# Two gated attention and expert layers on one core: the experts as two passes over the units, batches 0 to 3 and then 4 to 7, with the work of neighbouring stages written between their steps

## The chip, the cores and the metric

The kernel runs on one core of a Trainium2 chip. Its engines are TensorE (PE; its weight loads are shown as PEld), VectorE (DVE), ScalarE (ACT), GpSimd (POOL) and SyncE (SP, which here issues every DMA). Each works through its own instructions in program order and waits on semaphores. The metric is the device time of one execution in microseconds.

## The reference, cut to what matters

Eight batches of 100 query tokens of width 128 go through two layers. Each layer is a cross attention over 1444 context rows (16 heads of width 8) and then a mixture of experts, both added to the stream behind a gate.

```python
x = x + jnp.tanh(g_xattn[0]) * _L0_xattn_ref(_layernorm(x), ctx_1024, ctx_1024, ..., mask)
x = x + jnp.tanh(g_ffn[0]) * _L0_ffn_ref(_layernorm(x), ...)
x = x + jnp.tanh(g_xattn[1]) * _L1_xattn_ref(_layernorm(x), ctx_1024, ctx_1024, ctxb_2048x8, ...)
x = x + jnp.tanh(g_ffn[1]) * _L1_ffn_ref(_layernorm(x), ...)
# layer 0 experts: 64 experts in 8 groups, best 4 groups, best 8 experts; an expert takes 128 tokens in order
scores = sigmoid(x @ gate_weight.T); w = scores[topk] / (sum + 1e-20) * 2.5; kept where pos < 128
out = segment_sum(w * (silu(x @ w1[e].T) * (x @ w3[e].T)) @ w2[e].T) + shared(x)
# layer 1 experts: softmax over 8 experts, best 2
y = einsum('tei,ehi,te->th', silu(x @ gate_w[e].T) * (x @ up_w[e].T), down_w, w_te)
```

## The kernel before

**Attention.** Layer l works batch after batch, each in 12 slots, one for each tile of 121 keys. A slot holds four score products (L1157, and L1161 for the mask in layer 0), four exponentials on ACT (L845), the products with the values (L1178), and a "quad" of products into `pm` (L1127) whose maximum DVE takes (L427, L430, L434): the row maxima of the next batch are found a batch ahead. `beside(b, t)` adds keys (L1092), values (L1105) and the projected output of the batch before. Keys are kept as a high and a low part (`khi`, `klo`), which SP stacks into `kst` by 12 DMAs a batch.

**Experts.** Two experts of layer 0 make a unit of 128 rows: 33 units with the shared expert, 22 in layer 1. Every unit multiplies all 800 tokens, as two halves of 400 columns. `gate_up` runs, for each half, three products for the gate and three for the up part (L1266: high weights, low weights, low tokens), ACT takes the silu (L929), DVE multiplies (`prod`, L543), POOL weighs each row by its token's routing weight (`weigh`, L769; the weights come back from DRAM, `routing`, broadcast into `wb` by SP), and `down` (L1284) sums into two banks of `pm`. ACT and DVE split each unit's weights once into a high and a low part (L921, L531). Rings of 4 buffers hold `wts`, `wb` and the split weights.

**Between the stages** the order is written by hand. After attention 0: the last batch is projected and normed with a square root on ACT (L817), turned, routed for batches 6 and 7 (batches 0 to 5 are routed beside the last batch: `PARTS`), the ranks within each expert are counted for all 8 batches (L1342), the weights turned (L1321), copied, written to DRAM, read back, and only then does `weigh` run. After the experts, the sum is copied, turned and added, then comes the norm of all tokens, the queries, the first keys (L1044) and values, twelve quads of maxima of batch 0 with the keys of batch 1 between them, and then the first scores of attention 1.

```python
            attention(0)
            turn(1, "b")
            logits(0, "b")
            experts(0, opening=True)
```

## Time and profile before

| what | us |
|---|---|
| median of 2 runs (1026.64 to 1029.04) | 1027.84 |
| the profiled execution | 1028.09 |
| its span, first to last instruction | 1026.3 |
| busy: PE, DVE, ACT, POOL | 915.4, 664.0, 526.2, 279.0 |
| mean granted TensorE clock | 0.901 |

A busy PE here means that a matmul was in flight; the busy times say little of where time can be had. The stages are to be read one by one: attention 0 ends at 404.4 us of the span, `down` of the first unit starts at 436.3, the sum of the experts is closed at 552.6, the first scores of attention 1 come at 605.9, its last values end at 918.1, the second experts run from 942.4 to 1018.3.

### The profile page before, as it was taken

Reading aid. Unit: us, or ns where it says so; the run is one execution under the profiler, and the core shown is the slowest. Engines: PE = TensorE matmul, PEld = TensorE weight load, DVE = VectorE, ACT = ScalarE, POOL = GpSimd, SP = SyncE. Lnnn points to the kernel's source line nnn. Section 1 sums busy time; section 2 is a strip of 40 time slices with the busy share of each in tenths; the row PEclk is TensorE's granted clock in tenths of the full one; section 3 lists DMA queues with packets and bytes.
Section 4 is the critical chain, followed back from the end, with each engine's and each line's share of the span. In section 5 each row is a group of like instructions: output and inputs, shape, how many; then the busy total and the mean of one; then the engine's idle time right before and its main releaser. Section 6 shows DMA issues by size and latency. Waiting matters only on the chain.

```text
span 1026.3 us, 24023 instructions
## 1 busy us (share of the span) xinstructions
PE 915.4 (89%) x9702; PEld 616.3 (60%) x9702; DVE 664.0 (65%) x1312; ACT 526.2 (51%) x1104; POOL 279.0 (27%) x274
## 2 busy tenths in 40 slices
...
## 3 DMA queue, kind: packets, MB, share of 16 engines
...
HBM read 47.35 MB, written 0.65 MB: 47 GB/s over the span
## 4 chain that ended last, share of the span: by engine, by line
PE 79%; DVE 10%; ACT 6%; DMA 2%; issue 2%; POOL 0%; SPq 0%; POOLq 0%; DVEq 0%; ACTq 0%
PE ps L1157 21%; PE po L1178 16%; PE pm L1127 9%; PE pm L1284 7%; PE ps L1266 5%; PE pm L1266 5%; ACT probs L845 5%; PE ps L1161 4%; PE pc L1092 4%; PE pc L1105 4%; DVE mx_part L427 3%; DVE junk L430 2%; PE pc L1193 1%; DMA wb<-routing 1%; DMA ctxT<-in_ctxT 1%
## 5 line engine op out<-in xcount | busy, mean ns | idle before, releaser
L845 ACT ACTIVATE probs<-ps 121x400 f32<-121x400 f32 (+1 forms) x768 | 357.0, 503 | 213.8 <-PE ps L1161 125.2
L1157 PE MATMUL ps<-qst,kst 128*121 128x400 f32 (+3 forms) x768 | 320.4, 464 | 31.1 <-ACT probs L845 30.3
L427 DVE TENSOR_REDUCE mx_part<-pm 100x2 f32<-100x964 f32 x192 | 213.6, 1158 | 64.2 <-PE pm L1127 64.1
L1157 PEld LDWEIGHTS ps<-qst,kst 128*121 128x121 f32 (+3 forms) x768 | 142.9, 191 | 147.8 <-ACT probs L845 91.9
L1178 PE MATMUL po<-probs,vaug 121*32 121x100 f32 x6144 | 181.7, 262 | 1.3 <-ACT probs L845 1.3
L430 DVE CUSTOM_DVE_ANT_0 junk<-pm,negq 100x964 bf16<-100x964 f32 x128 | 143.7, 1158 | 52.0 <-PE pm L1127 51.8
L1178 PEld LDWEIGHTS po<-probs,vaug 121*32 121x32 f32 x6144 | 137.1, 114 | 55.6 <-ACT probs L845 32.2
L1127 PE MATMUL pm<-khi,qbd 32*100 32x482 f32 x768 | 131.2, 487 | 24.0 <-DVE mx_part L427 12.9
L769 POOL TENSOR_TENSOR tmpf<-vaug,wb 128x400 f32<-128x400 f32 x55 | 61.4, 1117 | 214.0 <-DMA wb<-routing 143.1
L543 DVE TENSOR_TENSOR vaug<-pm,tmpf 128x400 f32<-128x400 f32 x110 | 62.4, 573 | 84.8 <-PE pm L1266 67.1
L1161 PE MATMUL ps<-negT,ident_b 121*121 121x276 bf16 (+1 forms) x384 | 112.0, 292 | 0.0
L929 ACT ACTIVATE tmpf<-ps 128x400 f32<-128x400 f32 x110 | 55.2, 505 | 97.6 <-PE ps L1266 97.6
L1127 PEld LDWEIGHTS pm<-khi,qbd 32*100 32x100 f32 x768 | 47.4, 173 | 91.8 <-issue 32.8
L1266 PE MATMUL ps<-qsel,qst 128*128 128x400 f32 x330 | 98.5, 409 | 1.6 <-DVE qst L531 0.9
L434 DVE CUSTOM_DVE_ANT_0 junk<-pm,negq 100x482 bf16<-100x482 f32 x128 | 76.7, 655 | 22.6 <-PE pm L1127 22.6
L712 POOL TENSOR_TENSOR vaug<-vraw,early 121x512 f32<-121x512 f32 x24 | 26.9, 1121 | 220.1 <-ACT vraw L869 215.6
L1266 PE MATMUL pm<-qsel,qst 128*128 128x400 f32 x330 | 80.6, 353 | 0.0
L696 POOL TENSOR_TENSOR qst<-qsel,early 96x400 fp32r<-96x400 f32 x64 | 52.7, 855 | 87.2 <-PE po L1178 70.4
L1266 PEld LDWEIGHTS ps<-qsel,qst 128*128 128x128 f32 x330 | 64.8, 201 | 18.2 <-DVE qst L531 2.0
L712 POOL TENSOR_TENSOR vraw<-vraw,late 121x512 f32<-121x512 f32 x24 | 26.5, 1105 | 174.7 <-ACT vraw L869 174.5
L1266 PEld LDWEIGHTS pm<-qsel,qst 128*128 128x128 f32 x330 | 63.5, 197 | 0.1
L769 POOL TENSOR_TENSOR t<-vaug,wb 128x400 f32<-128x400 f32 x55 | 61.4, 1115 | 0.6 <-PE pm L1284 0.6
...
## 6 DMA issues: line engine op xcount, KB each, us to landing
kst<-khi SPq DMA_DIRECT2D x128, 180.5 KB, 3.8
wb<-routing SPq DMA_DIRECT2D x102, 200.0 KB, 3.6
...
kst<-klo SPq DMA_DIRECT2D x64, 180.5 KB, 3.9
...
kst<-kst SPq DMA_DIRECT2D x7, 180.5 KB, 3.7
...
```

What stands on the lines that cost most here:

```text
L427: ins = nc.vector.tensor_reduce(parts[:, 2 * i:2 * i + 2, j, x], bank, AX, ALU.max)
L430: ins = nc.vector.tensor_tensor_reduce(junk[:, i], bank, mask, 1.0, -3e38, ALU.add, ALU.max, parts[:, x + i, j, 0:1])
L434: ins = nc.vector.tensor_tensor_reduce(junk[:, i, g % 2, :], pm[0:S, g, 0:MAX_W], negq[:, NK - MAX_W:NK], 1.0, -3e38, ALU.add, ALU.max, pa ...
L543: nc.vector.tensor_tensor(tu[v], pm[:, 2 + v, 0:HALF], sg[v], ALU.mult)\
L769: nc.gpsimd.tensor_tensor(hw[v], tu[v], wb[slot][:, v * HALF:(v + 1) * HALF], ALU.mult).then_inc(m["weighted"], 1)
L845: nc.scalar.activation(probs[t % 2][0:r, g * GQ:(g + 1) * GQ], ps[0:r, n % 2, 0:GQ], ACT.Exp, scale=SCALE).then_inc(s["probs_ready"], 1)
L1127: mm = nc.tensor.matmul(pm[0:S, bank, 0:MAX_W], qbd[b % 2][rows, j * S:(j + 1) * S], khi[b % 2][rows, lo:lo + MAX_W], start=True, stop=Tru ...
L1157: mm = nc.tensor.matmul(ps[0:r, n % 2, 0:GQ], kst[b % 2][0:rows, g, t * KEY_TILE:t * KEY_TILE + r], qst[b % 2][0:rows, g * GQ:(g + 1) * GQ ...
L1161: mm = nc.tensor.matmul(ps[0:r, n % 2, 0:GQ].rearrange("p (j q) -> p j q", q=S)[:, :, MASK_ROWS:S], ident_b[0:r, 0:r], negT[0:r, t, MASK_R ...
L1178: mm = nc.tensor.matmul(po[32 * j:32 * j + 32, g * S:(g + 1) * S], vaug[b % 2][0:r, t, 9 * h:9 * h + 32], probs[t % 2][0:r, h * S:(h + 1) ...
L1266: mm = nc.tensor.matmul(dst, w, x, start=(k == 0), stop=(k == 2))
L1284: nc.tensor.matmul(pm[:, v, 0:HALF], wts[slot][:, 2, :], hw[v], start=False, stop=False, skip_group_check=True).then_inc(m["down_done"], 1)
```

## The change

The experts no longer run all tokens through a unit at a time. `experts(l)` now counts n from 0 to 2 x units - 1: first all units for the tokens of batches 0 to 3 (part "a"), then all units again for batches 4 to 7 (part "b"). A step n has one half's `gate_up(n)`, `down(n - 2)` (`LAG`), and whatever `beside_half(l, n)` puts there. A unit's weights are loaded, and split, once for each part; rings are 7 (`wts`), 5 (`wb`), 3 (split) and 3 (`hw`) deep.

Part "a" is normed at the end of batch 6, and turned, routed and ranked beside batch 7. The last batch's output, and norm, routing and ranks of part "b", go between the steps of pass a. From step 30 of layer 0 on, the keys and values of batches 0 and 1 of layer 1, then output, norm and queries of part "a", and 4 of the 12 first quads go between the steps; part "b" of these goes beside batch 0 of attention 1. The norms between stages no longer use ACT's square root but an integer start and three Newton rounds on DVE. The last output leaves in two halves.

```diff
-RING = 4
+W_RING, SPLIT_RING, WB_RING, H_RING = 7, 3, 5, 3
+LAG = 2
...
-PARTS = {"a": (0, 6), "b": (6, 8)}
-TURN_SLOT, LOGITS_SLOT = 4, 6
+PARTS = {"a": (0, HB), "b": (HB, B)}
+TURN_SLOT, LOGITS_SLOT, ROUTER_SLOT, RANKS_SLOT, ACROSS_SLOT = 0, 2, [3, 5], 7, 9
+STATS_AT, NORM_AT, TURN_AT, SPLIT_AT, LOGITS_AT, ROUTER_AT = 3, 4, 7, 8, 9, 10
+ROUTE_AT, RANKS_AT = [11, 11], 18
+ACROSS_AT = [20, 16]
+SCRATCH_AT = [22, 17]
+EARLY_K = [UNITS0 - 3, UNITS0 - 2, UNITS0 - 1, UNITS0 + 1, UNITS0 + 2, UNITS0 + 4]
+EARLY_V = [UNITS0, UNITS0 + 3, UNITS0 + 6, UNITS0 + 9, UNITS0 + 13, UNITS0 + 17]
+FIRST_OUT, FIRST_TURN, FIRST_QUERIES = 3, 10, 12
+FIRST_MAX, MAX_STEP, EARLY_PAIRS = UNITS0 + 16, 2, 8
+EARLY_QBD, EARLY_QST, EARLY_QSEL, EARLY_KST = [UNITS0 + 14, UNITS0 + 18], UNITS0 + 20, UNITS0 + 14, [UNITS0 + 3, UNITS0 + 20]
+LAST_OUT_SLOT, LAST_TURN_SLOT, LAST_QUERIES_SLOT = 1, 8, 9
...
+def inverse_roots(part):
+    b0, b1 = PARTS[part]
+    v, r, f = var[:, b0:b1], rstd[:, b0:b1], fix[:, b0:b1]
     several(nc.vector.bn_aggr(mv[:, b, :], stats[:, b, :]) for b in range(b0, b1))
-    v, r, f = var[:, b0:b1], rstd[:, b0:b1], fix[:, b0:b1]
-    step(nc.vector.tensor_scalar(v, mv[:, b0:b1, 1], EPS, None, ALU.add), f"var{p}{part}")
-    dve.wait_ge(act_done, ACT_MARK[f"root{p}{part}"])
-    step(nc.vector.reciprocal(r, r))
-    step(nc.vector.tensor_tensor(f, r, r, ALU.mult))
...
+    step(nc.vector.tensor_scalar(f.bitcast(I32), v.bitcast(I32), 1, None, ALU.arith_shift_right))
+    step(nc.vector.tensor_scalar(r.bitcast(I32), f.bitcast(I32), -1.0, float(ROOT_SEED), ALU.mult, ALU.add))
+    for _ in range(3):
+        step(nc.vector.tensor_tensor(f, r, r, ALU.mult))
+        step(nc.vector.scalar_tensor_tensor(f, f, -0.5, v, ALU.mult, ALU.mult))
+        step(nc.vector.scalar_tensor_tensor(r, f, 1.5, r, ALU.add, ALU.mult))
...
+def prod(l, n):
+    m = M[l]
+    dve.wait_ge(m["silu_done"], n + 1)
+    dve.wait_ge(m["up_ready"], n + 1)
+    if n >= 2:
+        dve.wait_ge(m["weighted"], n - 1)
+    nc.vector.tensor_tensor(tu[n % 2], up_bank[n % 2][:, 0:HALF], sg[n % 2], ALU.mult).then_inc(m["prod_done"], 1)
...
+def rest_of_half(l, n):
+    if n == 0:
+        normalise_last(l)
+    if n == 1:
+        take_back_last(l)
+    if n == 2:
+        add_out_last(l)
+    if n == STATS_AT:
+        token_stats([B - 1])
+        inverse_roots("b")
+    if n == NORM_AT:
+        normalised(range(HB, B), f"xn{2 * l + 1}b")
+    if n == SPLIT_AT:
+        split_tokens(l, "b")
+    r = n - ROUTE_AT[l]
+    if l == 0:
+        if r == 0:
+            route0_groups("b")
+        if 1 <= r < 3:
+            route0_maxima("b", (r - 1) * 2 * NG, r * 2 * NG)
+        if r == 3:
+            route0_best("b")
+        if r == 5:
+            route0_chosen("b")
+        if r == 7:
+            weights0("b")
+        if n == RANKS_AT + 1:
+            weights0_kept("b")
+    else:
+        if n == LOGITS_AT + 1:
+            route1_logits("b")
+        if r == 1:
...
+def first_half(n):
+    k = n - UNITS0
+    for i in range(6):
+        if n == EARLY_K[i] + 1:
+            early_k_low(i // 3, i % 3)
+    if k == FIRST_OUT + 1:
+        moe_out(0, "a")
+    if k == FIRST_OUT + 2:
+        token_stats(range(0, HB))
+    if k == FIRST_OUT + 3:
+        inverse_roots("a")
+    if k == FIRST_OUT + 5:
+        normalised(range(0, HB), "xn2a")
+    if k == FIRST_QUERIES + 1:
+        queries1("a")
+    p = (n - FIRST_MAX) // MAX_STEP
+    if n >= FIRST_MAX and (n - FIRST_MAX) % MAX_STEP == 0 and p < EARLY_PAIRS:
+        early_max(p)
 def experts(l):
-    m = M[l]
...
+    for n in range(2 * units):
+        prod(l, n)
+        if n + 2 < 2 * units:
+            weights_low(l, n + 2)
+        rest_of_half(l, n)
+        if l == 0:
...
+def beside_half(l, n):
+    last_out(l, n)
+    if n == TURN_AT:
+        turn(2 * l + 1, "b")
+    if n == LOGITS_AT:
+        pe.wait_ge(A[l]["tail_step"], B * TAIL)
+        logits(l, "b")
+    if n == RANKS_AT and l == 0:
+        ranks("b")
+    if n == ACROSS_AT[l]:
+        weights_across(l, "b")
+    if n == UNITS[l] + FIRST_OUT:
+        sum_out(l, "a")
+    if l == 0:
+        for i in range(6):
+            if n == EARLY_K[i]:
+                if i >= 1:
+                    pe.wait_ge(A[1]["klo_ready"], i)
+                if sum(at < n for at in EARLY_V):
+                    pe.wait_ge(A[1]["vraw_ready"], sum(at < n for at in EARLY_V))
+                early_k(i // 3, i % 3)
+            if n == EARLY_V[i]:
+                pe.wait_ge(A[1]["klo_ready"], sum(at < n for at in EARLY_K))
+                if i >= 1:
+                    pe.wait_ge(A[1]["vraw_ready"], i)
+                early_v(i // 3, i % 3)
+        if n == UNITS0 + FIRST_TURN:
+            turn(2, "a")
+        if n == UNITS0 + FIRST_QUERIES:
+            queries1("a")
+        p = (n - FIRST_MAX) // MAX_STEP
+        if n >= FIRST_MAX and (n - FIRST_MAX) % MAX_STEP == 0 and p < EARLY_PAIRS:
+            early_max(p)
...
-    def gate_up(u, slot):
-        pe.wait_ge(m["w_low"], u + 1)
-        for v in range(2):
-            cols = slice(v * HALF, (v + 1) * HALF)
-            if not (isinstance(u, int) and u == 0):
...
-    def down(u, slot):
-        for v in range(2):
-            pe.wait_ge(m["weighted"], u * 2 + (v + 1))
-            nc.tensor.matmul(pm[:, v, 0:HALF], wts[slot][:, 2, :], hw[v], start=False, stop=False,
-                             skip_group_check=True).then_inc(m["down_done"], 1)
...
-    for v in range(2):
-        nc.tensor.matmul(pm[:, v, 0:HALF], zero_b[:, 0:128], zero_b[:, 0:HALF], start=True, stop=False,
...
+    def gate_up(n):
+        v, slot = n // units, n % SPLIT_RING
+        pe.wait_ge(m["w_low"], n + 1)
+        if n % units == 0:
+            pe.wait_ge(dve_done, marks[f"tokens{l}{'ab'[v]}"])
+        if n >= 2:
+            pe.wait_ge(m["silu_done"], n - 1)
+        product(gate_bank[n % 2][:, 0:HALF], w_hi[slot][:, 0, :], w_lo[slot][:, 0, :], x_hi[v], x_lo[v])\
+            .then_inc(m["gate_ready"], 1)
+        if n >= 2:
+            pe.wait_ge(m["prod_done"], n - 1)
+        product(up_bank[n % 2][:, 0:HALF], w_hi[slot][:, 1, :], w_lo[slot][:, 1, :], x_hi[v], x_lo[v])\
+            .then_inc(m["up_ready"], 1)
+    def zeros(v, start):
...
+    def down(n):
+        v = n // units
+        if n % units == 0:
+            zeros(v, True)
+        pe.wait_ge(m["weighted"], n + 1)
+        nc.tensor.matmul(sum_bank[v][:, 0:HALF], wts[n % W_RING][:, 2, :], hw[n % H_RING], start=False, stop=False,
+                         skip_group_check=True).then_inc(m["down_done"], 1)
+        if n % units == units - 1:
+            step(zeros(v, False), f"moe_sum{l}{'ab'[v]}")
+    for n in range(2 * units):
+        gate_up(n)
+        if n >= LAG:
+            down(n - LAG)
+        beside_half(l, n)
+    for n in range(2 * units - LAG, 2 * units):
+        down(n)
...
+    for n in range(2 * units):
+        if n + W_RING < 2 * units:
+            weights(n + W_RING)
+        if n == SCRATCH_AT[l]:
+            rows_out("b")
+        if n + WB_RING < 2 * units:
+            spread(n + WB_RING)
+        if l == 0:
+            if n == SCRATCH_AT[0]:
+                context(1, 0, 0)
+                context(1, 1, 1)
+            for b in range(2):
+                for g in range(G):
+                    if n == EARLY_KST[b] + g:
+                        sp.wait_ge(A[1]["klo_ready"], b * 3 + 3)
+                        stack_part(b, g)
+            for i, (part, tile, mark) in enumerate(((0, qhi, "qhi1a"), (1, qhi, "qhi1a"), (2, qlo, "q_ready1a"))):
+                if n == EARLY_QSEL + i:
```

On TensorE at the end of attention 0, the program before has, from the last product with the values on:

```order
L1178 MATMUL po<-probs1,vaug1 32x100 x16
L1193 MATMUL pc<-early,oraw 100x128 x4
L1198 MATMUL pc<-early,onorm 128x100
L1202 MATMUL pc<-late,onormT 100x128
L1065 MATMUL ps<-early,xn 128x100 x2
L1074 MATMUL pm<-late,xnT 100x64 x2
L1266 MATMUL ps<-qsel,qst0 128x400 x3
```

and the changed one (L1611 is `gate_up`, L1526 the turning of the last output):

```order
L1426 MATMUL po<-probs1,vaug1 32x100 x16
L1611 MATMUL ps<-qsel,w_hi0 128x400
L1611 MATMUL ps<-qsel,w_lo0 128x400
L1611 MATMUL ps<-qsel,w_hi0 128x400
L1611 MATMUL pm<-qsel,w_hi0 128x400
L1611 MATMUL pm<-qsel,w_lo0 128x400
L1611 MATMUL pm<-qsel,w_hi0 128x400
L1526 MATMUL pc<-early,oraw 100x128 x4
```

The last batch's output (L1193, now L1526) moves behind the first gate and up products, and the products of the other half leave this place.

On TensorE at the start of layer 1, the program before has the sum's turning (L1313), keys, norm and queries of all tokens, values and quads in a row:

```order
L1313 MATMUL ps<-early,vaug0 100x128 x8
L1044 MATMUL pc<-ctxT0,late 128x482
L1044 MATMUL pm<-ctxT0,late 128x482
L1044 MATMUL pm<-ctxT0,late 128x480
L1030 MATMUL ps<-early,xn 128x100 x8
L1036 MATMUL ps<-xnT,late 128x400 x2
L1052 MATMUL pm<-late,ctxT0 121x128 x8
L1052 MATMUL po<-late,ctxT0 121x128 x4
L1127 MATMUL pm<-khi0,qbd0 100x482 x8
L1092 MATMUL pc<-ctxT1,late 128x482
```

and the changed one has, in steps 31 and 32 of the experts of layer 0 (L1640 is `down`, L1543 a chunk of the keys of batch 0):

```order
L1611 MATMUL pm<-qsel,w_hi1 128x400
L1640 MATMUL pm<-oraw,wts1 128x400
L1543 MATMUL pc<-ctxT0,late 128x482
L1611 MATMUL ps<-qsel,w_hi2 128x400
L1611 MATMUL ps<-qsel,w_lo2 128x400
L1611 MATMUL ps<-qsel,w_hi2 128x400
L1611 MATMUL pm<-qsel,w_hi2 128x400
```

Each chunk of keys now stands behind a whole step of the experts, and all pass through the one bank `pc`.

On VectorE at the routing of the last batches, the program before has the two weight splits and then the routing alone:

```order
L585 TENSOR_SCALAR ctxT0<-ctxT1 100x128
L586 RECIPROCAL ctxT1<-ctxT0 100x128
L587 TENSOR_TENSOR ctxT0<-ctxT1,late 100x128
L588 MAX vaug0<-ctxT0 100x8 x16
L589 TENSOR_TENSOR gsc<-vaug0 100x16
L618 TENSOR_TENSOR xn<-gsc 100x128
```

and the changed one has, from step 11 on, `prod` (L659) and a split (L648) ahead of each piece of it:

```order
L659 TENSOR_TENSOR qlo<-pm,tmpf 128x400
L648 TENSOR_TENSOR w_lo1<-wts6,w_hi1 128x256
L767 TENSOR_SCALAR ctxT0<-ctxT1 100x256
L768 RECIPROCAL ctxT1<-ctxT0 100x256
L769 TENSOR_TENSOR ctxT0<-ctxT1,late 100x256
L659 TENSOR_TENSOR qhi<-pm,tmpf 128x400
L648 TENSOR_TENSOR w_lo2<-wts0,w_hi2 128x256
L775 MAX klo1<-ctxT0 100x8 x16
L659 TENSOR_TENSOR qlo<-pm,tmpf 128x400
```

The pieces stand in the engine's one queue between the `prod` of one step and of the next.

## Rows read from the trace of the kernel before

**Rows 1.** One line a stage of the run: busy time (instructions) by engine, clock, DMA share, GB/s.

```profile
404.40:436.30 31.90, 16.79 (x83) 13.91 (x83) 15.78 (x66) 9.15 (x16) 1.07 (x2) 0.58 0.16 41
436.30:552.60 116.30, 114.92 (x506) 93.35 (x506) 57.81 (x94) 42.14 (x91) 70.86 (x65) 0.98 0.59 170
552.60:605.90 53.30, 33.23 (x114) 14.94 (x114) 45.70 (x72) 10.56 (x16) 19.42 (x19) 0.63 0.53 121
605.90:918.10 312.20, 295.32 (x4062) 188.56 (x4062) 210.21 (x247) 209.09 (x442) 68.68 (x71) 0.92 0.26 59
918.10:942.40 24.30, 13.10 (x47) 10.45 (x47) 11.09 (x35) 9.16 (x16) 1.04 (x2) 0.64 0.14 39
942.40:1018.30 75.90, 75.23 (x329) 60.77 (x330) 36.44 (x61) 27.42 (x58) 47.55 (x43) 0.98 0.53 154
1018.30:1026.30 8.00, 1.44 (x11) 0.83 (x8) 1.50 (x2) 0.83 (x1) 0.00 (x0) 0.85 0.19 51
```

**Rows 2.** The chain that ended last, in order of time, one round of the experts: start us, us, what.

```profile
463.10 1.34 PE pm L1284 x4
466.61 1.34 PE pm L1284 x4
```

**Rows 3.** Groups of instructions in the first expert stage, 436.3 to 552.6 us.

```profile
L769 POOL TENSOR_TENSOR t<-vaug,wb 128x400 f32<-128x400 f32 x33 | 37.0, 1123 | 0.3 <-PE pm L1284 0.3
L543 DVE TENSOR_TENSOR vaug<-pm,tmpf 128x400 f32<-128x400 f32 x64 | 36.3, 573 | 46.9 <-PE pm L1266 38.6 <-POOL tmpf L769 7.9 <-POOL t L769 0.4
L531 DVE TENSOR_TENSOR qst<-wts,qst 128x256 fp32r<-128x256 f32 x30 | 22.1, 737 | 15.8 <-ACT qst L921 15.2
```

**Rows 4.** Timeline of two engines there: start us, us, engine, line, operation [idle before].

```profile
460.35 0.43 DVE L531 TENSOR_TENSOR qst<-wts,qst 128x256 fp32r<-128x256 f32 x1
470.97 1.05 POOL L769 TENSOR_TENSOR tmpf<-vaug,wb 128x400 f32<-128x400 f32 x1 [1.37 <-PE pm L1284]
471.13 1.17 DVE L531 TENSOR_TENSOR qst<-wts,qst 128x256 fp32r<-128x256 f32 x1 [0.34 <-ACT qst L921]
```

**Rows 5.** The chain that ended last, between attention 0 and the experts.

```profile
409.50 0.18 DVE rstd L338
412.13 1.28 ACT L833
413.42 0.29 ACT ctxT L833
420.44 3.34 PE pc L1342 x36
```

**Rows 6.** The chain that ended last, from experts 0 into attention 1.

```profile
571.05 2.25 DVE mx_part L427 x2
590.06 0.62 DVE klo L414
605.86 0.63 PE ps L1157
632.63 0.81 PE pc L1092 x2
638.97 0.88 PE pc L1105 x8
```

**Rows 7.** Busy time in two stretches of routing: batches 0 to 5, batches 6 and 7.

```profile
389.50:403.90 14.40, 12.57 (x221) 8.21 (x224) 13.82 (x80) 8.87 (x20) 0.00 (x0) 1.00 0.01 2
413.70:420.40 6.70, 3.54 (x12) 3.18 (x12) 6.17 (x36) 2.29 (x3) 0.00 (x0) 0.75 0.00 1
```

**Rows 8.** DMA issues: out<-in, count, size, median us to landing.

```profile
kst<-khi SPq DMA_DIRECT2D x128, 180.5 KB, 3.8
wb<-routing SPq DMA_DIRECT2D x102, 200.0 KB, 3.6
```

**Rows 9.** Busy time and clock: first scores of attention 1, and its last batch.

```profile
605.90:631.40 25.50, 24.20 (x204) 13.49 (x204) 13.20 (x13) 10.99 (x23) 0.00 (x0) 0.50 0.00 1
877.00:918.10 41.10, 36.42 (x453) 24.79 (x453) 4.94 (x17) 23.78 (x51) 0.00 (x0) 0.67 0.01 2
```

More of the change, by code:

```diff
@@ L50 @@
 EPS = 1e-5
+ROOT_SEED = 0x5f3759df
 TOK = B * S
@@ L112, in experts_of, with spread_landed @@
     cut = min(I1 * (e + 1) - lo, 128)
-    return [(0, cut, e), (cut, 128, e + 1)] if cut < 128 else [(0, 64, e), (64, 128, e)]
+    return [(0, cut, e), (cut, 128, e + 1)] if cut < 128 else [(0, 128, e)]
+def spread_landed(l, n):
+    return 16 * sum(len(experts_of(k % UNITS1)) if l else 1 for k in range(n % WB_RING, n + 1, WB_RING))
 def landed(n, slot, ring, each):
@@ new lines, in split_tokens, with route0_of @@
+                v = b0 // HB
+                dve.wait_ge(act_done, ACT_MARK[f"xnT{2 * l + 1}{part}"])
+                step(nc.vector.tensor_copy(x_hi[v], xnT[:, cols]))
+                step(nc.vector.tensor_tensor(x_lo[v], xnT[:, cols], x_hi[v], ALU.subtract), f"tokens{l}{part}")
+            r3 = lambda ap: ap.rearrange("p (b e) -> p b e", e=E0)
+            def route0_of(part):
+                b0, b1 = PARTS[part]
+                return b0, b1 - b0, slice(b0 * E0, b1 * E0), slice(b0 * NG, b1 * NG)
@@ new lines, in route1_of, with route1_logits @@
+            def route1_of(part):
+                b0, b1 = PARTS[part]
+                return [rt[0][:, k * 64 + b0 * E1:k * 64 + b1 * E1] for k in range(3)] + [rsum[:, b0:b1], b0]
+            def route1_logits(part):
+                lg, ex, sl, total, b0 = route1_of(part)
+                raw = e3(logits_bank[part][0:S, 0:HB * E1])
+                dve.wait_ge(pe_done, PE_MARK[f"logits1{part}"])
+                step(nc.vector.tensor_reduce(total, raw, AX, ALU.max))
+                step(nc.vector.tensor_tensor(e3(lg), raw, total.unsqueeze(2).broadcast_to([100, HB, E1]), ALU.subtract),
+                     f"logits_sub{part}")
@@ L1334, in _ @@
             attention(0)
-            turn(1, "b")
-            logits(0, "b")
-            experts(0, opening=True)
-            pe.wait_ge(dve_done, marks["chosenb"])
-            for b in range(B):
-                for c in range(b + 1):
-                    mm = nc.tensor.matmul(pc[0:S, b * E0:(b + 1) * E0], (before_b[:] if c == b else ones_b[0:S, 0:S]),
-                                          rsel_b[:, c, :], start=(c == 0), stop=(c == b))
-            step(mm, "ranks")
-            weights_across(0, E0)
             experts(0)
-            first_k(1)
-            transpose_tokens(2)
-            queries(1)
-            first_v(1)
             attention(1)
-            turn(3, "b")
-            logits(1, "b")
-            experts(1, opening=True)
-            weights_across(1, E1)
             experts(1)
+            sum_out(1, "b")
         @block.sync
@@ L1414, in attention @@
                 context(l, 2, 0)
-                stack(l, 1, 1)
+                if l == 0:
+                    stack(l, 1, 1)
                 row(l, 0)
+                if l == 0:
+                    shared_rows()
                 context(l, 3, 1)
                 row(l, 1)
+                if l == 1:
+                    for part, tile, mark in ((0, qhi, "qhi1b"), (1, qhi, "qhi1b"), (2, qlo, "q_ready1b")):
+                        sp.wait_ge(dve_done, marks[mark])
+                        queries_out(1, part, tile, slice(HALF, TOK))
                 for b in range(2, B):
```

897 lines of the change are left out of this document (507 added, 390 removed), and 3 rows, old and new, of the table PE_STEPS.

## The prediction

> **What bounds the kernel now.** I first read one line a stage [rows 1]. In the first expert stage TensorE (PE) is busy 114.92 of 116.30 us at 0.98 of its clock: it is the bound there, and in the second one too (75.23 of 75.90). The chain that ended last repeats PE's four-product steps 3.51 us apart, one unit of 128 rows for all tokens [rows 2], so half a unit costs 1.757 us. The other engines have slack: VectorE (DVE) 57.81, ScalarE (ACT) 42.14, GpSimd (POOL) 70.86. Between the stages it is otherwise: the 31.90 us behind attention 0 hold 16.79 us of PE at 0.58 of its clock, the 53.30 behind the first experts 33.23 at 0.63, the 24.30 before the second 13.10 at 0.64, the last 8.00 only 1.44. Those four stretches are 117.5 us in which PE waits in turn for norm, routing, ranks, copies and DMA. The chain names the links: a table load on ACT, small steps on DVE, ranks at half clock [rows 5], quads of maxima, low parts of the keys [rows 6].
>
> By stages, the time before is: attention 0 to 404.4; gap and experts 148.2; to the first scores 53.3; attention 1 312.2; gap and experts 100.2; end 8.0; together 1026.3, and 1.8 outside the span make the execution's 1028.1. The median of the runs is 0.3 us below, so nothing is corrected. What a measurement of this kernel can tell from no change is about 2%, 1007.3 to 1048.4.
>
> **Attention 0.** In its last batch the routing goes from six batches to four, and the ranks of part a (about half of 3.34 us [rows 5]), their turning, casts and a copy join it. Routing six batches kept DVE busy 13.82 of 14.40 us at the stage's end, two batches 6.17 of 6.70 [rows 7]; four are by line between them 10. What leaves and what comes nearly cancel: end at 403.9, bounds -2.6 (two table loads of 1.28 gone [rows 5]) to +2.
>
> **Experts of layer 0.** The gap behind attention 0 goes as a stage. 66 steps of 1.757 are 116.0, no less than before, since each half step has the same seven products; loading and splitting each unit twice is work of DMA, ACT and DVE only. What was in the gaps must now go through PE between these steps. Side products: ranks at most 26/36 of 3.34 = 2.4 [rows 5]; six chunks of keys at 0.81 = 4.9, six of values at 0.88 = 5.3, both at full clock [rows 6]; the rest (last output, turnings, logits, sum, queries, sixteen products of four quads) an estimate of 8: the gap's 16.79 us are 9.7 at full clock [rows 1], about half of it ranks and products of the first unit that are counted already, and a sixth of the 20.9 (33.23 at 0.63) of the next gap. Together 21.
>
> Stalls are the open cost, since no row shows a step of experts beside such work. The engines wait in program order: a piece on DVE stands ahead of the next `prod`, and `gate_up` two steps later waits for that `prod`. One DVE step of spare is what LAG and two banks give; a piece costs what exceeds it.
> - Norm of part b, n = 3 and 4: eleven dependent steps of 0.18 [rows 5] are 2.0 us, with `prod` 0.57 and the split: about 2 lost.
> - Two table loads of 1.28 on ACT for the router's exponential and back: 2.6, half of it hidden by the two banks: 0.5 to 1.
> - Routing, steps 11 to 19: 10 from [rows 7] and 2.2 for the weights, 12.2 on DVE. Nine steps also need `prod` 0.57 and a split each. The split takes 0.43 free, but 1.17 when a POOL multiply of 1.05 runs, as it ends just when that ends [rows 4]; the mean is 0.737 with `weigh` at 1.123 [rows 3]. So nine steps cost 9 x 1.0 at the least + 12.2 + 2 for such waits = 23.2, against 9 x 1.757 = 15.8: 7.5 lost.
> - Copies, rows to DRAM and the contexts in SP's queue ahead of `spread`: 3, covered in part by five `wb` buffers.
> - Keys, n = 30 to 37: all chunks use one bank, so a chunk waits until DVE has taken the one before. When chunks stand in successive steps a cycle goes `gate_up` 1.07 (six products at full clock, an estimate from the seventh's share), `prod` 0.57, split 0.43, `klo` 0.62, chunk 0.81 and hand-overs 0.2 = 3.7 against 1.757 + 0.81 = 2.57: 1.13 in five steps, 0.4 in two: 6.5.
> - Norm and queries of part a 2; DMA of the key stacks and query selections, n = 47 to 56, 3; values on POOL 1; fill at the end 1.3.
>
> Together 27, bounds 10 (each piece fits into the slack that [rows 1] show on DVE) and 45 (next part). 116 + 21 + 27 = 164 against 148.2.
>
> **To the first scores.** Eight of the twelve quads remain, each 2.25 us of DVE [rows 6]: 18.0; the first score product 0.63, and 4.5 for the last bank's closing, copy and rest: 23.1 against 53.3. This is the largest gain, 30.2 us. If the keys were not ready it would be lost: one stack of 180.5 KB lands 3.8 us after issue [rows 8], and the steps of issue lie ten and more steps ahead.
>
> **Attention 1.** Batch 0 takes in sum, norm and queries of part b and gives up three value chunks of 0.88 [rows 6]; its first 25.5 us run at 0.50 of the clock already and hold 24.20 us of PE [rows 9]. +1, and -0.5 in batch 7, where routing is ahead: 312.7, bounds 309 to 318.
>
> **Experts of layer 1 and the end.** 44 x 1.757 = 77.3, side products 3.5 (a sixth of layer 0's 21; no keys, values or ranks), stalls 10.8: start at half clock 3.5 (batch 7 ran at 0.67 [rows 9]), norm 2, routing 2.5, tables 0.5, queue 1, end 1.3. That is 91.6 against 100.2. Of the last 8.0 half the sum's work is already done: 6.6.
>
> **The sum.** 403.9 + 164 + 23.1 + 312.7 + 91.6 + 6.6 = 1001.9, and 1.8 outside: 1004.
>
> A rule of the Trainium skill weighs against this in one place. [Rows 5] show ACT's 1.28 us load, and ACT's next work starts 0.01 us behind it. The Trainium skill ("ScalarE: Activation LUTs", What ACT_TABLE_LOAD costs) has a drain of about 1.38 us beside the load, 2.66 for a switch of function table. By the rows two switches in an expert stage cost 2.6 us of ACT, by the page 5.3; the sum would come to about 1007 by the page. No such drain is to be seen here, and I keep the rows.
>
> **Rivals.**
> *The side work hides.* For it: DVE, ACT and POOL idle 45 to 74 us of the first expert stage [rows 1], and the two banks let a late `prod` be made up only if PE waits less than a step. Then stalls fall from 27 to 10 and from 10.8 to 5: 1004 - 17 - 5.8 = 981; with less in the attention as well, 972.
>
> *The clock falls inside the experts.* Place: the routing steps 11 to 19, the keys 30 to 37, the starts of both stages, where PE now works 1.757 us and then waits. For it: in batch 7 of attention 1 PE was busy 36.42 of 41.10 us and had 0.67 of its clock [rows 9], while in the experts with 114.92 of 116.30 it had 0.98 [rows 1]; both gaps have 0.58 to 0.64. Against it: in routing of six batches PE was busy 12.57 of 14.40 and had 1.00 [rows 7]. Price: at half clock a step is 3.51 instead of 1.757. DVE hides part of that in the routing: nine steps lose about 0.9 more each, 8; the keys' cycle goes from 3.7 to 5.9, seven times 2.2 = 15; the two starts 10. Together 33: 1037, slower than before. It decides from the point where about fourteen steps more (24 / 1.757) run at half clock with nothing to hide it. The Trainium skill ("TensorE: Matmul & The Clock Gate", HAM oscillation) has this as a rule: bursts of products with waits between them each start at half rate. By that rule this rival would be the forecast, 1037; the rows go both ways.
>
> *The weights don't arrive.* Each half step now loads what a whole one did: a weight tile of about 192 KB and a `wb` of 200.0 KB [rows 8] in 1.757 us are 228 GB/s. Before, the stage moved 170 GB/s with DMA engines busy 0.59 of the time [rows 1], so the bound is 170 / 0.59 = 288, and a broadcast of `wb` lands in 3.6 us with five in flight. If 170 were all that it can do, 26.5 MB for 66 steps and some 5.7 MB of stacks and contexts take 189 us, 25 more than the sum, and layer 1 twelve more: 1041.
>
> *It doesn't do what it says*: part a's weights come too late for the first `down`, because ranks and copies at the end of batch 7 wait; then 10 us of the gap return: 1014, inside the forecast's own range.
>
> **How the numbers follow.** The forecast 1004, 990 to 1016, has 0.55, with the last rival in it; hidden side work 0.22 (970 to 990); the clock 0.14 (1016 to 1045); DMA 0.09 (1016 to 1045). The range to hold 8 in 10 cuts the lower tenth of the second case and the upper half of the last two: 972 to 1032. Faster by over 2% (below 1007.3): 0.22 + 0.65 of 0.55 = 0.58. Slower by over 2% needs the clock and more: 0.05. Between: 0.37.
>
> **What will show it.** `down` of the first unit should come 4 to 8 us behind attention 0's end, not 32. The first expert stage should last about 164 us from there, with a step of 1.757 where nothing stands beside it (20 to 28, 57 to 64), 2.6 in routing and 3.7 in the keys of n = 30 to 32; if the steps stay at 1.757 to 2.5 there, side work hides; if the granted clock falls below 0.8 in these stretches, the second rival; if PE waits for `wts` or `wb` in plain steps and the DMA share is near 1, the third. The stretch to the first scores should be 23 us with eight quads, the second expert stage 92, the end 6.6. The forecast is wrong most likely in the stalls, 38 us that no row shows, and in the 8 us of side products that I only apportioned.

## The result and the profile after

The changed kernel takes 1175.89 us (11 runs), the one before 1024.59 us (10 runs of the same comparison): ratio 1.1456, 95% interval 1.1414 to 1.1498. The prediction said 1004 and a range to 1032. By stages of the profiled execution, cut where the prediction cut them (the experts end with the product that closes their sum):

| stage, us | before | predicted | after | with wb broadcast by two DMAs (`e1_split`) |
|---|---|---|---|---|
| attention 0 ends | 404.4 | 403.9 | 401.6 | 401.2 |
| to the end of experts 0 | 148.2 | 164 | 339.3 | 184.9 |
| to the first scores | 53.3 | 23.1 | 22.3 | 22.0 |
| attention 1 | 312.2 | 312.7 | 314.9 | 310.4 |
| experts 1 | 100.2 | 91.6 | 90.8 | 91.4 |
| end | 8.0 | 6.6 | 5.5 | 5.2 |

Five of six terms are within 2.5 us, though attention 1 alone spreads over 11 us from run to run (see the experiments), so that its agreement says little. All of the miss lies in one stage. The changed kernel's windows by stage (length, busy time by engine, clock, DMA share, GB/s; compare [rows 1]):

```profile
401.60:740.90 339.30, 212.77 (x675) 140.55 (x671) 106.66 (x264) 65.57 (x151) 88.18 (x87) 0.75 0.32 96
740.90:763.24 22.34, 13.22 (x42) 4.46 (x41) 20.33 (x20) 2.02 (x3) 2.04 (x3) 0.50 0.07 19
763.24:1078.10 314.86, 297.74 (x4049) 187.53 (x4047) 221.41 (x292) 205.74 (x440) 62.18 (x65) 0.91 0.26 61
1078.10:1168.90 90.80, 84.53 (x387) 68.02 (x383) 51.30 (x126) 40.25 (x94) 48.50 (x44) 0.98 0.70 182
```

In the first expert stage no engine is the bound: PE is busy 213 of 339 us, DVE 107, and DMA has a mean share of 0.32 at 96 GB/s, less than in the second one, whose steps are alike but run well (0.70, 182 GB/s). The timeline of three engines and SP's queue from 455 us on (start, us, engine, line, operation; in brackets the idle time before and what ended it):

```profile
455.25 4.13 SPq L1760 DMA_DIRECT2D wts<-in_experts  x1
...
457.96 1.03 POOL L961 TENSOR_TENSOR oraw<-qlo,wb 128x400 f32<-128x400 f32 x1 [3.83 <-DMA wb<-routing]
458.41 0.40 ACT L1128 CAST w_hi<-wts 128x256 fp32r<-128x256 f32 x1 [4.05 <-DMA wts<-in_experts]
...
459.04 0.94 PE L1640 MATMUL pm<-oraw,wts 128*128 128x400 f32 x2 [1.46 <-POOL oraw L961]
...
459.43 0.49 SPq L1771 DMA_DIRECT2D wb<-routing  x1
459.96 4.38 SPq L1760 DMA_DIRECT2D wts<-in_experts  x1
...
462.64 1.02 POOL L961 TENSOR_TENSOR tmpf<-qhi,wb 128x400 f32<-128x400 f32 x1 [3.65 <-DMA wb<-routing]
463.08 0.40 ACT L1128 CAST w_hi<-wts 128x256 fp32r<-128x256 f32 x1 [3.86 <-DMA wts<-in_experts]
...
463.72 0.94 PE L1640 MATMUL pm<-tmpf,wts 128*128 128x400 f32 x2 [2.64 <-POOL tmpf L961]
```

`down` (L1640) comes every 4.68 us instead of 1.757. It waits for GpSimd's `weigh` (L961), and that for the broadcast of the routing weights into `wb`. SP spends about 4 us on issuing a load of `wts` (3.9 to 4.9 us between 440 and 530 us) that takes it 0.33 us in the plain steps of e1_split: it stands, with all that it has to issue behind. Who waited for the issues of `wb`, all 66 of them (engine, tile and line: us, times):

```profile
  POOL tmpf L961: 117.7, 21
  POOL oraw L961: 84.2, 22
  POOL hw L961: 83.5, 22
```

That is 285 us of waiting by one engine; 46.8 of it stand ahead of its first multiply, 40.1 of these before the stage begins. And the DMA view of 440 to 530 us (busy share of 16 engines in tenths and GB/s in 40 slices of 2.25 us; issues with KB each and median us to landing):

```profile
DMA  3132322213141414131222222231414141414210
GB/s 126 51 97 86 77 101 69 102 63 111 51 125 50 125 49 126 48 123 45 76 96 71 105 70 103 65 117 46 123 49 125 50 126 50 128 49 128 86 47 31
...
wts<-in_experts SPq DMA_DIRECT2D x18, 192.0 KB, 12.4
wb<-routing SPq DMA_DIRECT2D x17, 200.0 KB
```

The share swings between 1 and 4 tenths: bursts of weights, and in between a steady 0.1 at 50 GB/s. Two engines that never rest are 2/16 = 0.125. The trace's records of single DMA packets say it directly: in these 90 us exactly two packets are in flight for 65% of the time, and a row of 1600 B takes 67 ns in the median, 23.9 GB/s for one engine. The mean of sixteen hides a full resource.

The edit behind it is one that the prediction passed over. In layer 0 `spread` used to issue two DMAs a unit, each from one row to 64 partitions [rows 8]. It now issues one, whose source has the two rows as its leading dimension.

### The profile page after: what moved, and what is told of

Read it like the earlier page. It is cut to its first block and busy times, and to the rows that moved or that the text cites. A ratio compares the mean times of both kernels' runs of the same rounds, so it can differ in the third digit from the quotient of the medians.

```text
span 1174.4 us, 24416 instructions
## 1 busy us (share of the span) xinstructions
PE 973.4 (83%) x9702; PEld 633.4 (54%) x9702; DVE 685.5 (58%) x1428; ACT 529.3 (45%) x1152; POOL 271.2 (23%) x272
## 5 line engine op out<-in xcount | busy, mean ns | idle before, releaser
L498 DVE TENSOR_REDUCE mx_part<-pm 100x2 f32<-100x964 f32 x184 | 204.6, 1158 | 78.3 <-PE pm L1371 78.3
L1405 PEld LDWEIGHTS ps<-qst,kst 128*121 128x121 f32 (+3 forms) x768 | 142.6, 190 | 145.8 <-ACT probs L1049 91.6
L1426 PE MATMUL po<-probs,vaug 121*32 121x100 f32 x6144 | 180.9, 261 | 1.5 <-ACT probs L1049 1.5
L648 DVE TENSOR_TENSOR w_lo<-wts,w_hi 128x256 fp32r<-128x256 f32 x110 | 52.7, 479 | 190.6 <-ACT w_hi L1128 190.5
L1128 ACT CAST w_hi<-wts 128x256 fp32r<-128x256 f32 x110 | 44.1, 401 | 230.0 <-DMA wts<-in_experts 230.0
L1371 PE MATMUL pm<-khi,qbd 32*100 32x482 f32 x752 | 128.8, 493 | 18.7 <-DVE mx_part L501 9.0
L1611 PE MATMUL ps<-qsel,w_hi 128*128 128x400 f32 x220 | 118.5, 539 | 10.9 <-DVE w_lo L648 10.8
L1611 PE MATMUL pm<-qsel,w_hi 128*128 128x400 f32 x220 | 87.6, 398 | 0.0
L1611 PEld LDWEIGHTS ps<-qsel,w_hi 128*128 128x128 f32 x220 | 49.5, 225 | 35.9 <-DVE w_lo L648 21.5
L659 DVE TENSOR_TENSOR qhi<-pm,tmpf 128x400 f32<-128x400 f32 x55 | 31.5, 572 | 55.7 <-ACT tmpf L1136 35.3
L1409 PEld LDWEIGHTS ps<-negT,ident_b 121*121 121x121 bf16 (+1 forms) x384 | 53.0, 138 | 3.4 <-issue 3.4
```

Source lines behind the costliest of these rows:

```text
L498: ins = nc.vector.tensor_reduce(parts[:, 2 * i:2 * i + 2, j, x], bank, AX, ALU.max)
L1371: mm = nc.tensor.matmul(pm[0:S, bank, 0:MAX_W], qbd[b % 2][rows, j * S:(j + 1) * S], khi[b % 2][rows, lo:lo + MAX_W], start=True, stop=Tru ...
L1405: mm = nc.tensor.matmul(ps[0:r, n % 2, 0:GQ], kst[b % 2][0:rows, g, t * KEY_TILE:t * KEY_TILE + r], qst[b % 2][0:rows, g * GQ:(g + 1) * GQ ...
L1409: mm = nc.tensor.matmul(ps[0:r, n % 2, 0:GQ].rearrange("p (j q) -> p j q", q=S)[:, :, MASK_ROWS:S], ident_b[0:r, 0:r], negT[0:r, t, MASK_R ...
L1426: mm = nc.tensor.matmul(po[32 * j:32 * j + 32, g * S:(g + 1) * S], vaug[b % 2][0:r, t, 9 * h:9 * h + 32], probs[t % 2][0:r, h * S:(h + 1) ...
L1611: mm = nc.tensor.matmul(dst, w, x, start=(k == 0), stop=(k == 2))
```

## Experiments

Each run is the changed kernel with the edit shown, unless it says otherwise. Times are medians; the ratio is to the kernel before, with its 95% interval. Attention 1, whose products no edit changes, took 305 to 316 us from one profiled execution to the next (granted clock 0.95 to 0.90), so small edits are judged by the length of the first expert stage, from the first `gate_up` to the closing product. Each such length is of one traced execution. By their intervals only e11_best and e12_keys are faster by more than 2%; e8_all and e10_stack_later lie across that line, and e1_split, e5_lead16, e6_stacks, e7_ctx and e9_late_wait stay within it. "Over plain" means: longer than the same number of steps of 1.757 us.

**e1_split: two DMAs of 64 partitions.**

```diff
...
-sp.dma_start(to[:], scratch[0][base + 2 * u:base + 2 * u + 2, :].unsqueeze(1)
-             .broadcast_to([2, 64, HALF])).then_inc(m["wb_in"][n % WB_RING], 16)
+for i in range(2):
+    sp.dma_start(to[64 * i:64 * i + 64, :], scratch[0][base + 2 * u + i:base + 2 * u + i + 1, :]
+                 .broadcast_to([64, HALF])).then_inc(m["wb_in"][n % WB_RING], 16)
```

> The changed kernel, but in layer 0 each half unit's weights are broadcast into wb by two DMAs of 64 partitions each (as the kernel before has it), not by one DMA whose source has a leading dimension of 2. Theory (few DMA engines: a transfer with a leading dimension of 2 runs on two of the 16 DMA engines, so that 200 KB take 4.7 us): the steps of layer 0 go from 4.7 to about 1.76 us where nothing stands beside them, the first expert stage from 339 to about 165 us, the time to about 1002, since all other stages are already within 3 us of the prediction. Rival 1 (the doubled traffic of weights and wb, or SP's queue with its waits, sets 4.7 us): the same bytes and one more DMA a step, so 4.7 us stay, time 1170 to 1190.

Measured: 1018.53 us, 0.9928 (0.9897 to 0.9959), and a first expert stage of 184.9 us:

```profile
401.15:586.00 184.85, 153.17 (x675) 112.47 (x671) 111.91 (x264) 65.30 (x152) 90.91 (x86) 0.94 0.61 177
```

Plain steps are back at 1.76 us. Same bytes from the same two rows, one DMA more a step, 157 us less: rival 1 falls. The stage is still 20 us longer than expected, which is followed below.

**e2_62: 62 and 2 partitions.** As e1_split with `for lo, hi in [(0, 62), (62, 64)]` inside.

> As the run before it, but each of the two broadcasts is cut into a DMA of 62 partitions and one of 2: plain two-dimensional transfers, whose count of partitions has no divisor from 3 to 16. Theory, in the form that a DMA spreads over the largest number of engines up to 16 that divides its leading count (62: two, 2: two): one engine again moves 64 rows of 1600 B a step, steps of 4.7 us, time about 1175. Rival 2 (what is slow is the three-dimensional form with a step of zero in its middle, not the count): plain transfers, steps of 1.76, time about 1005. Rival 1 expects 4.7 us here too, and is told apart by the other run.

Measured: 1176.65 us, 1.1481 (1.1429 to 1.1533). Steps of 4.7 us, with plain two-dimensional transfers; the DMA view of 440 to 530 us shows the same steady 0.1:

```profile
DMA  2332141314141414132131414141414141414110
...
wts<-in_experts SPq DMA_DIRECT2D x18, 192.0 KB, 8.3
wb<-routing SPq DMA_DIRECT2D x35, 96.9 KB
wb<-routing SPq DMA_DIRECT2D x35, 3.1 KB
```

So it is the count, not the form.

**e3_before_merged: the kernel before with the merged broadcast.**

```diff
...
-for i in range(2):
-    sp.dma_start(wb[slot][64 * i:64 * i + 64, :],
-                 scratch[0][bass.ds(u * 2 + i, 1), :].broadcast_to([64, TOK])).then_inc(m["wb_in"][slot], 16)
+sp.dma_start(wb[slot][:], scratch[0][bass.ds(u * 2, 2), :].unsqueeze(1)
+             .broadcast_to([2, 64, TOK])).then_inc(m["wb_in"][slot], 16)
```

> The kernel before, with this alone changed: in layer 0 a unit's two broadcasts of 64 partitions x 800 become one DMA with a leading dimension of 2. Theory: 64 rows of 3200 B on each of two engines, twice the 4.7 us of a half unit, so 9.4 instead of 3.5 us a unit: 33 x 5.9 = 195 us more, about 1220. Rival 1 (two passes and their traffic): nothing of it is in this kernel, 1025 to 1030.

Measured: 1201.41 us, 1.1723 (1.1661 to 1.1785). The slowdown needs nothing of the two passes. A unit takes 8.8 us on average (32 units from 448.0 to 729.5 us), not 9.4.

**e4_51: 51 and 13 partitions.** As e2_62 with `[(0, 51), (51, 64)]`.

> As the first of these runs, but each broadcast of 64 partitions is cut into DMAs of 51 and 13. Theory: 51 = 3 x 17 runs on three engines, 13 on thirteen, so that the busiest engine moves 2 x 18 = 36 rows a step instead of 64: 4.7 x 36 / 64 = 2.6 us a step, a first expert stage of about 66 x 2.6 = 175 to 195, time 1010 to 1035, clearly between the runs with 64 and with 62. Rival 2: as with 64, about 1002. Rival 1: 1170 or more.

Measured: 1064.16 us, 1.0383 (1.0328 to 1.0439), steps of 2.89 us (26 steps from 407.5 to 482.5). The order is as expected, the size not: I had left out that each engine also carries a sixteenth of the weights, 12.3 KB a step. With it the fullest engine moves 64 x 1600 B + 12.3 KB = 114.7 KB in 4.7 us, 24.4 GB/s; at that rate 36 rows take 2.86 us, and the 64 rows of 3200 B of e3_before_merged 8.9 us. One number now fits three runs.

**e5_lead16: the same single DMA, with a leading dimension of 16.**

```diff
...
-sp.dma_start(to[:], scratch[0][base + 2 * u:base + 2 * u + 2, :].unsqueeze(1)
-             .broadcast_to([2, 64, HALF])).then_inc(m["wb_in"][n % WB_RING], 16)
+sp.dma_start(to[:], scratch[0][8 * (base + 2 * u):8 * (base + 2 * u + 2), :].unsqueeze(1)
+             .broadcast_to([16, 8, HALF])).then_inc(m["wb_in"][n % WB_RING], 16)
...
-sp.dma_start(scratch[l][v * ROUTE_ROWS[l]:v * ROUTE_ROWS[l] + e, :], wT[part][0:e, :]).then_inc(m["w_out"], 16)
+sp.dma_start(scratch[0][8 * v * ROUTE_ROWS[0]:8 * (v * ROUTE_ROWS[0] + e), :].rearrange("(e c) n -> e c n", c=8),
+             wT[part][0:e, :].unsqueeze(1).broadcast_to([e, 8, HALF])).then_inc(m["w_out"], 16)
...
```

> The changed kernel with its one three-dimensional broadcast a step kept, but with a leading dimension of 16 in place of 2: the routing rows of layer 0 are written to DRAM eight times each (one DMA), and a step reads 16 rows, each for 8 partitions. Few DMA engines: 16 engines, so no 4.7 us steps, about as with two DMAs of 64 partitions (1018.5) or better. Rival 2 (the form with a step of zero): 1175. Second question, why the run with two DMAs took 184 us for the first expert stage and not 164: theory SP (SP's issue of 0.5 to 0.6 us a DMA, three a step of 1.757, and up to four more beside query selections and key stacks, is full from step 47 on: 53.9 us of issue between 520 and 580 us, and ACT waits 21 us for weights there): one DMA less a step gives back 5 to 9 us, 1010 to 1014. Theory bytes (it is the traffic of stacks and queries that delays the weights): the same bytes, 1016 to 1020.

Measured: 1018.9 us, 0.9883 (0.9813 to 0.9953); stage 181.1 us. One three-dimensional DMA a step, and no 4.7 us: of 430 to 464 us the DMA view says

```profile
wb<-routing SPq DMA_DIRECT2D x13, 200.0 KB, 3.0
wts<-in_experts SPq DMA_DIRECT2D x13, 192.0 KB, 2.5
```

The cause is closed: leading counts of 2, 62 and 2, 51 and 13, 64, and 16 gave steps of 4.7, 4.7, 2.9, 1.76 and 1.76 us. On the second question the stage is 4 us shorter, and its steps say more. The last 29 of them are 19.6 us over plain, for 27.2 in e1_split (26.4 and 26.7 in e9_late_wait and e7_ctx, which issue there as e1_split does): one DMA less a step is worth about 7 us there, as theory SP had it. About half of that is lost again before: the first `down` comes 1.1 us later, the next 26 steps take 1.7 us more. The larger write to DRAM is a likely reason, and wasn't tried.

**e6_stacks and e7_ctx: spreading bursts** (on e1_split).

```diff
# e6_stacks
-if n == EARLY_KST[b] + g:        # starts UNITS0 + 3, UNITS0 + 20
+if n == EARLY_KST[b] + 3 * g:    # starts UNITS0 + 3, UNITS0 + 17
# e7_ctx
-    context(1, 1, 1)
+if n == SCRATCH_AT[0] + 5:
+    context(1, 1, 1)
```

> The run with two broadcasts of 64 partitions, and the key stacks of batches 0 and 1 of layer 1 issued at every third step (36 to 45, 50 to 59) and not at four steps in a row (36 to 39, 53 to 56). Theory SP and theory bytes both expect a gain of the burst at 53 to 56, in which a step has six DMAs to issue, 3.5 us for 1.757: 4 to 7 us, 1011 to 1015. If the step lengths from 53 on come from VectorE's maxima or from TensorE's clock, it stays at 1018.

> The run with two broadcasts of 64 partitions, and the second context of layer 1 (722 KB) loaded five steps after the first, not right behind it. The step behind both takes 7.67 us, with ACT and GpSimd waiting for weights and wb that queue behind 1.44 MB. Theory (a burst that the rings of 7 and 5 can't cover, while one context of 2.6 us can be covered): that step falls to 2 to 3 us, gain 4 to 6, 1013 to 1015. Rival (the rings are no cover, SP being just in time): each context costs 2.5 to 3 us on its own, no gain.

Measured: e6_stacks 1021.37 us, 0.9895 (0.981 to 0.998), stage 180.9 us, 4 less as a stage, nothing clear in the time. e7_ctx 1018.14 us, 0.9887 (0.9823 to 0.995), stage 183.0: the two steps at the contexts still take 3.93 and 5.38 us, 5.8 over plain. In e1_split, e6_stacks and e10_stack_later, which are alike in these steps, they are 7.2, 5.3 and 4.6 over, so 5.8 is no change. My burst of contexts was not the cause there.

**e8_all: e5_lead16, e6_stacks and e7_ctx together.**

> The three edits together (leading dimension of 16 in one DMA a step, key stacks at every third step, second context five steps later). If stalls of the first expert stage are SP's issue and the burst of the contexts, it falls from 184 to 166 to 170 us and the time to 1000 to 1004, which is what was predicted for the changed kernel; if theory bytes holds, 1008 to 1012.

Measured: 1012.34 us, 0.9839 (0.9762 to 0.9916), stage 179.0 us, not 166 to 170. Two things show in its trace (of the longest of its four executions, 1021.07 us). From 554 to 584 us the DMA engines are full:

```profile
DMA  9999798998999999999999999999999999989720
...
q1 hardware_dynamic: 3482, 6.81, 97.6%
```

6.84 MB in 30 us are 228 GB/s. With fewer issues the DMA engines are the full resource here, so theory SP and theory bytes each have a part; how much of the time is whose, these runs don't separate. Nor is 228 GB/s what sixteen busy engines always move. While the kernel before issues nothing but key stacks (attention 1, 693 to 700 us), and while e1_split loads the two contexts (468.5 to 471.5 us), the DMA views say

```profile
DMA packets 371, 1.46 MB, mean 208 GB/s; under 512 B 121, under 2 KB 121, under 8 KB 370
q1 hardware_dynamic: 370, 1.44, 98.7%
kst<-khi SPq DMA_DIRECT2D x6, 180.5 KB, 3.7
...
DMA packets 228, 1.22 MB, mean 408 GB/s; under 512 B 16, under 2 KB 16, under 8 KB 228
q1 hardware_dynamic: 228, 1.22, 99.9%
```

A row of 5776 B takes 453 ns in the stacks, which go from SBUF to SBUF, and 221 ns in the contexts, which come from DRAM. So a stack holds the engines about twice as long as its bytes say. And at step 22 SP stands before it issues the next `wb`, because it waits there until part b's routing rows have landed in DRAM. In e1_split (SP's queue, then PE behind it):

```profile
462.39 0.48 SPq L1785 DMA_DIRECT2D routing<-vraw  x1
465.17 1.08 SPq L1773 DMA_DIRECT2D wb<-routing  x2
...
469.56 0.94 PE L1640 MATMUL pm<-tmpf,wts 128*128 128x400 f32 x2 [1.09 <-POOL tmpf L961]
477.23 1.53 PE L1640 MATMUL pm<-hw,wts 128*128 128x400 f32 x2
```

**e9_late_wait: that wait five steps later** (on e7_ctx).

```diff
-sp.wait_ge(m["w_out"], 16 * (v + 1))
+if v == 0 or l == 1:
+    sp.wait_ge(m["w_out"], 16 * (v + 1))
...
+if n == UNITS0 - WB_RING - 1:
+    sp.wait_ge(m["w_out"], 32)
```

> The run with the second context five steps later, and SP's wait for the landing of part b's routing rows in DRAM moved from step 22 to step 27, just ahead of the first broadcast that reads them. In the runs so far SP stands still there for 2.3 to 5.7 us with weights, wb and contexts queued behind it, and moving the second context alone left the stage's excess at steps 29 and 30 at about 6 us (3.93 and 5.38 us). Theory wait: both steps fall to under 3 us, first expert stage 183 to about 178. Rival (bytes: each context takes the DMA engines for 2.6 us and the rings don't cover it): 182 to 183, no change.

Measured: 1014.9 us, 0.9896 (0.9861 to 0.9931). The two steps take 1.76 and 2.60 us, 0.8 over plain, well below the 4.6 to 7.2 of the runs with the wait; the stage takes 176.9, 6.1 less than e7_ctx: theory wait holds. The wait moved alone, with both contexts at one step, wasn't tried.

**e10_stack_later: batch 1's key stacks in attention 1** (on e1_split).

```diff
-if l == 0:
-    stack(l, 1, 1)
+stack(l, 1, 1)
...
-for b in range(2):
+for b in range(1):
```

> The run with two broadcasts of 64 partitions, and the key stacks of batch 1 of layer 1 (12 DMAs of 180.5 KB) left to attention 1, where layer 0 has them too. From step 53 on 12 steps took 36.3 us instead of 21.1, with SP issuing 54 of 60 us in one run and the DMA engines 97.6% busy at 228 GB/s in the run with fewer issues. If these two share the cause, taking 2.2 MB and 12 issues out of the stretch gives 6 to 9 us back: first expert stage 185 to 176 to 179, attention 1 as before. If it is VectorE's maxima and the clock: within 2 us of 185.

Measured: 1002.55 us, 0.977 (0.9716 to 0.9825). The stage takes 173.9 us, 11 less, more than expected; DMA share in its last 34 us 0.72. Of all single edits behind the first this one gives most. It takes out issues and bytes together, so it doesn't tell the two theories apart.

**e11_best and e12_keys: all five edits; then also keys at other steps.**

```diff
-EARLY_K = [UNITS0 - 3, UNITS0 - 2, UNITS0 - 1, UNITS0 + 1, UNITS0 + 2, UNITS0 + 4]
+EARLY_K = [UNITS0 - 5, UNITS0 - 3, UNITS0 - 1, UNITS0 + 1, UNITS0 + 5, UNITS0 + 7]
```

> Leading dimension 16 in one DMA a step, stacks of batch 0 at every third step, stacks of batch 1 in attention 1, second context five steps later, late wait for the routing rows. If the gains of the single edits add up, the first expert stage takes 168 to 173 us (179 with the first three edits of these five), and the time is 1002 to 1008; if what one edit frees another takes, 176 to 179, 1010.

> The run before it, with the six chunks of keys at steps 28, 30, 32, 34, 38, 40 in place of 30, 31, 32, 34, 35, 37. In steps 30 to 37 the measured period with a chunk in each step is 3.85 to 4.2 us (3.7 was predicted) and stalls cost 7 us. If the one bank with VectorE's low part is the limit, every second step leaves it time: a chunk's step at about 2.6 us, 4 to 6 us back, 997 to 1004. If the chain is as slow at any distance (TensorE waits for the same links), no change.

Measured: e11_best 1003.49 us, 0.9751 (0.9705 to 0.9797), stage 170.6. That lies in the range I gave for gains that add up, but they don't: 184.9 less the single ones of 3.8, 4.0, 1.9, 6.1 and 11 would be 158. Three of the edits relieve the same last stretch, and the gain at the contexts is mostly gone: these two steps are 4.2 over plain, for 0.8 in e9_late_wait, and SP's issue of the first context takes 2.27 us, for 0.59 there. Whether the rows written eight times do that wasn't tried. e12_keys 1000.96 us, 0.9756 (0.972 to 0.9792), stage 168.3. The two can't be told apart in time. In e12_keys the steps of three spaced chunks take 2.56 to 2.58 us, as expected, but the first one now comes too early, and PE waits for the context:

```profile
472.72 1.95 PE L1543 MATMUL pc<-ctxT,late 128*128 128x482 f32 x2 [4.24 <-DMA ctxT<-in_ctxT]
```

That step takes 8.8 us, which eats most of the gain. A first chunk two steps later wasn't tried. The windows of e11_best, the best shown against before:

```profile
400.70:571.30 170.60, 148.46 (x675) 111.39 (x671) 110.86 (x264) 65.06 (x151) 91.04 (x86) 0.97 0.70 192
571.30:593.30 22.00, 11.91 (x42) 4.08 (x41) 20.25 (x20) 2.02 (x3) 2.99 (x4) 0.62 0.26 63
593.30:898.40 305.10, 286.47 (x4048) 181.14 (x4046) 221.12 (x292) 205.74 (x440) 62.27 (x65) 0.95 0.27 64
898.40:987.60 89.20, 83.03 (x391) 66.89 (x383) 51.47 (x126) 40.56 (x94) 48.71 (x44) 1.00 0.67 185
```

PE is busy 148.5 of 170.6 us at 0.97 of its clock, against 212.8 of 339.3 at 0.75.

## Why the prediction was wrong

**The step that failed** is in the term for the experts of layer 0, where loading each unit twice "is work of DMA, ACT and DVE only", and in the rival of the weights, where the broadcast "lands in 3.6 us with five in flight" and the bound was 170 / 0.59 = 288 GB/s. Both carried the price of the old DMAs, [rows 8] and [rows 1], over to a new one of another shape. A transfer's bytes were costed, not the engines that it gets. e1_split, e2_62, e3_before_merged, e4_51 and e5_lead16, and the two packets in flight, show that it runs on two of sixteen: 4.7 us a step for 1.757, worth 157 of the 172 us by which the time was missed. The Trainium skill ("DMA: Bandwidth & Descriptors", Why a DMA increments its semaphore by 16 and not by 1) states the rule: a transfer issued this way runs on the largest number of engines up to 16 that divides the slowest dimension, not counting dimensions of one, of source and destination. The runs with 2, 62, 51, 64 and 16 agree with it. It spoke against this change and was there to be weighed.

**The rival "the weights don't arrive"** named the right wait, for `wb`, and the wrong sign for it: it would show, I wrote, as a DMA share near 1. It came with a share of 0.32. Its bound of 288 GB/s is not borne out either: contexts moved at 408, key stacks at 208.

**The clock** did fall in the stage (0.75), where PE waited, and is back at 0.94 to 0.97 without those waits: here it follows the stall. Half-clock steps are hidden in a period of 4.7 us. In e1_split 20.5 us of the stage remain at half clock (1.2 of 2.4 GHz), in or behind steps of 4.0 to 7.7 us, with PE busy for 15.6 of them; by an estimate from these (half of the busy time) the rival has at most 8 us of its own.

**Sizes of the stalls**, seen once the broadcast is mended. In e1_split the stage is 184.9 us, 68.9 over 66 plain steps, where 48 were predicted (21 products, 27 stalls). By the starts of `down` (4.8 of the 68.9 lie ahead of the first one and behind the last):
- The first comes 5.4 us behind the end of attention 0, as predicted (4 to 8); the 26 steps that hold norm, tables, routing and ranks are 14.3 us over plain. With about 6 of products (ranks 2.4 and a part of the 8 that I apportioned) that leaves 8, for 10 predicted. The wait of a weight split for GpSimd, 2 us in that sum, is there but rarer: in the kernel before 14 of 30 splits begin while a multiply runs, and each of them ends 0.28 us behind it; in e1_split only 14 of 64 begin so, and 50 take 0.41 to 0.43 us.
- The steps at the contexts: 7.2 over, 3 predicted "covered in part by five `wb` buffers". e9_late_wait shows what the step left out: less the DMA queued ahead than SP waiting for a landing, with the queue behind it.
- The keys: 8 steps of 29.5 us, 15.4 over. Products and closings are about 8 of it, stalls about 7, for 6.5 predicted. The cycle through one bank is as it was worked out (3.7), 3.85 to 4.2:

```profile
482.73 1.07 PE L1543 MATMUL pc<-ctxT,late 128*128 128x482 f32 x2 [1.37 <-DVE klo L672]
...
484.74 0.83 PE L1640 MATMUL pm<-tmpf,wts 128*128 128x400 f32 x2
...
485.08 0.67 ACT L1141 ACTIVATE khi<-pc,late 128x482 fp32r<-128x482 f32 x1
...
485.82 0.71 DVE L672 SCALAR_TENSOR_TENSOR klo<-pc,late,khi 128x482 fp32r<-128x482 f32 x1
...
486.59 1.07 PE L1543 MATMUL pc<-ctxT,late 128*128 128x480 f32 x2 [1.01 <-DVE klo L672]
```

- The 17 steps after these, beside values, output, norm and queries of part "a" and the first quads: 12.0 over. Four groups of values at 0.88 are 3.5 of it; the rest isn't split between products and stalls.
- The last 12 steps: 36.3 us, 15.2 over, where "key stacks and query selections 3" and a fill of 1.3 stood. SP issued for 55.7 of the 60 us from 520 to 580 at about 0.6 us a DMA, and with fewer issues the DMA engines were full. I had counted these transfers' bytes against a mean share, a stack's like any other, and SP's issues not at all. One step of 5.6 us there is GpSimd, which waits for the query selections ahead of the next `weigh`; this wait is read from the trace alone, and wasn't tried:

```profile
552.26 0.85 POOL L892 TENSOR_TENSOR qst<-qsel,early 96x400 fp32r<-96x400 f32 x1 [4.29 <-DMA qsel<-qlo]
553.07 1.02 POOL L961 TENSOR_TENSOR tmpf<-qhi,wb 128x400 f32<-128x400 f32 x1
```

**What was right**: the gap behind attention 0 goes, the stretch to the first scores falls from 53.3 to 22 us (eight quads at 2.2), the second experts take 91, the end 5.2 to 5.5. "Side work hides" is not borne out: it would have made the stage 147 us (164 less 17), and the shortest seen is 168.3, of which DMA waits such as the 8.8 us step are a part. The kernel that the sum was for, with a broadcast no worse than before, is e1_split: 1018.5 us, above the forecast's own 990 to 1016. That five edits bring 1003.5 is luck for the 1004: they take out stalls that the sum had too small.
